# Attention probabilities turned by a plain transpose, their sums' reciprocals moved to the value sums, and the side jobs of the stage placed from one table

## What was changed

The turning becomes a transpose against the identity, so the probabilities stay unnormalised. The sums of all 36 units of a batch are kept; VectorE inverts twelve at a time, GpSimd widens these twelve columns to 32 equal columns each, TensorE transposes them (jobs rb0 to rb2), ScalarE copies the result to SBUF, and VectorE multiplies it in where it reads the value sums of a group of four heads. The two tables of slots and the slot numbers written in the loops become one table, PLACE, counted from the first slot of a batch's own round, with new numbers for nearly every job.

```diff
-POST_SLOT = {
-    "pj0": 9, "pj1": 13, "pj2": 15, "x1t0": 20, "x1t1": 21, "gate": 24,
-    "sg0": 26, "su0": 27, "sg1": 28, "su1": 29, "sct": 29, "sg2": 30, "su2": 31,
-    "sd0": 33, "sd1": 34, "sd2": 34,
+PLACE = {
+    "tap0_0": -65, "tap0_1": -56, "tap1": -57, "tap2": -55, "tap3": -52, "tap4": -48, "tap5": -50,
+    "tap6": -47, "tap7": -45, "tap8": -48, "tap9": -46, "tap10": -42, "tap11": -49, "tap12": -39, "pw00": -36,
+    "pw01": -36, "pw10": -34, "pw11": -34, "fold": -31, "dfa0": -30, "dfa1": -30, "dfb0": -29, "dfb1": -29,
+    "dfb2": -29, "unfold": -28, "rs1": -28, "scaled": -27, "st2": -25, "rs2": -24, "norm": -23, "xt0": -22,
+    "xt1": -20, "hb": -6, "q0": -19, "k0": -17, "q1": -15, "k1": -13, "v0": -16, "v1": -9, "v2": -6,
+    "rb0": 15, "rb1": 28, "rb2": 41, "pj0": 45, "pj1": 47, "pj2": 51, "st3": 52, "rs3": 52, "norm3": 55,
+    "x1t0": 57, "x1t1": 58, "gate": 60, "sc": 64, "sg0": 60, "su0": 61, "sg1": 61, "su1": 62, "sct": 69,
+    "sg2": 64, "su2": 65, "sd0": 66, "sd1": 67, "sd2": 69,
 }
-PRE_SLOT = {
-    "pw00": 0, "pw01": 1, "pw10": 2, "pw11": 3, "dfa0": 7, "dfa1": 8,
-    "dfb0": 10, "dfb1": 11, "dfb2": 12, "xt0": 17, "xt1": 17,
-    "q0": 18, "k0": 19, "q1": 20, "k1": 21, "v0": 22, "v1": 23, "v2": 25,
-}
...
-TAP_SLOT = [19, 20, 21, 22, 23, 24, 25, 26, 27, 29, 31, 32]
...
-        psum_row = sb("psum_row", [TT, RING])
-        prec = sb("prec", [TT, RING])
-        diag = sb("diag", [TT, RING, TT])
+        psum_row = sb("psum_row", [TT, UNITS])
+        prec = sb("prec", [TT, UNITS])
+        wide = sb("wide", [TT, GU * VP])
+        recT = sb("recT", [128, S])
...
-            def spread(b, u, par):
...
-                pool.tensor_tensor(diag[:, u % RING], ident[0:TT, 0:TT], prec[:, u % RING:u % RING + 1].broadcast_to([TT, TT]),
-                                   ALU.mult).then_inc(diag_done, 1)
...
+            def widen(b, u, par):
+
+                g = u // GU
+                pool.wait_ge(rec_done, NG * b + g + 1)
...
+                pool.tensor_tensor(wide[:].rearrange("p (u e) -> p u e", e=VP),
+                                   zero[0:TT, 0:GU * VP].rearrange("p (u e) -> p u e", e=VP),
+                                   prec[:, g * GU:(g + 1) * GU].unsqueeze(2).broadcast_to([TT, GU, VP]), ALU.add).then_inc(wide_done, 1)
...
-                pe.wait_ge(diag_done, n + 1)
                 for kt in range(NT):
-                    mm = pe.matmul(psT[0:TT, u % 2, kt * 128:kt * 128 + TT], prob[:, u % RING, kt * TT:(kt + 1) * TT],
-                                   diag[:, u % RING], start=True, stop=True)
+                    mm = pe.transpose(psT[0:TT, u % 2, kt * 128:kt * 128 + TT], prob[:, u % RING, kt * TT:(kt + 1) * TT],
+                                      ident[0:TT, 0:TT])
                 mm.then_inc(t_ready, 1)
...
+                elif kind == "rb":
+                    pe.wait_ge(wide_done, NG * b + n + 1)
+                    for qt in range(NT):
+                        mm = pe.transpose(bank[:, qt * TT:(qt + 1) * TT], wide[:, qt * QUAD * VP:(qt + 1) * QUAD * VP],
+                                          ident[0:TT, 0:TT])
...
+                elif kind == "rb":
+                    ge(act, o_read, NG * b + n)
+                    i = act.copy(recT[:], bank[:, 0:S])
...
-                dve.reciprocal(prec[:, u % RING:u % RING + 1], psum_row[:, u % RING:u % RING + 1]).then_inc(rec_done, 1)
+                dve.reciprocal(prec[:, g * GU:(g + 1) * GU], psum_row[:, g * GU:(g + 1) * GU]).then_inc(rec_done, 1)
...
-                dve.tensor_copy(oT[:, g, :], psO[:, 0, 0:S]).then_inc(o_read, 1)
+                dve.wait_ge(done[f"rb{g}"], b + 1)
+                dve.tensor_tensor(oT[:, g, :], psO[:, 0, 0:S], recT[:], ALU.mult).then_inc(o_read, 1)
```

More of the change, by code:

```diff
@@ L78, in _ @@
                     at = n
-POST_SLOT = {
-    "pj0": 9, "pj1": 13, "pj2": 15, "x1t0": 20, "x1t1": 21, "gate": 24,
-    "sg0": 26, "su0": 27, "sg1": 28, "su1": 29, "sct": 29, "sg2": 30, "su2": 31,
-    "sd0": 33, "sd1": 34, "sd2": 34,
-}
-PRE_SLOT = {
[3 rows of a table removed]
-}
-SLOT = {**POST_SLOT, **PRE_SLOT}
-ORDER = sorted(SLOT, key=lambda name: SLOT[name])
+PLACE = {
[8 rows of a table added]
+}
+TAPS = [f"tap{n + 1}" for n in range(2 * K - 2)]
+JOBS = [name for name in PLACE if name[:2] in ("pw", "df", "xt", "rb", "pj", "x1", "ga", "sg", "su", "sd")
+        or name in ("sct", "q0", "k0", "q1", "k1", "v0", "v1", "v2")]
+ORDER = sorted(JOBS, key=lambda name: PLACE[name] % UNITS)
 BANK = {name: n % 2 for n, name in enumerate(ORDER)}
 SPLIT = ["q0", "k0", "q1", "k1"]
-ON_ACT = {"dfa0", "dfa1", "dfb0", "dfb1", "dfb2", "xt0", "xt1", "x1t0", "x1t1", "gate", "v0", "v1", "v2"}
-TAP_SLOT = [19, 20, 21, 22, 23, 24, 25, 26, 27, 29, 31, 32]
+ON_ACT = {"rb0", "rb1", "rb2", "dfa0", "dfa1", "dfb0", "dfb1", "dfb2", "xt0", "xt1", "x1t0", "x1t1", "gate", "v0", "v1", "v2"}
 class Round:
@@ L110, in __init__, with due, batch, parity @@
         self.pre, self.post, self.conv, self.prev = pre, post, conv, prev
+    def due(self, slot, place):
+        q, at = divmod(place, UNITS)
+        return at == slot and (self.conv, self.pre, self.attn, self.post)[q + 2]
     def has(self, name):
-        return self.post if name in POST_SLOT else self.pre
-    def batch(self, name):
-        return self.b - 1 if name in POST_SLOT else self.b + 1
+        return self.due(PLACE[name] % UNITS, PLACE[name])
+    def batch(self, name, lag=0):
+        return self.b - (PLACE[name] + lag) // UNITS
+    def parity(self, name, lag=0):
+        return (self.par + (PLACE[name] + lag) // UNITS) % 2
     def before(self, name):
@@ L224, in phase1 @@
         t_ready, av_done = sem("t_ready"), sem("av_done")
-        rec_done, diag_done, pt_done = sem("rec_done"), sem("diag_done"), sem("pt_done")
+        rec_done, wide_done, pt_done = sem("rec_done"), sem("wide_done"), sem("pt_done")
         part1_done, part2_done, part3_done = (sem(n) for n in ("part1_done", "part2_done", "part3_done"))
@@ L352, in rstd, with last_part @@
                 return pool.tensor_tensor(rs[:], rs[:], mhalf[0:TT, :], ALU.pow)
-            def spread(b, u, par):
-                n = b * UNITS + u
-                pool.wait_ge(rec_done, n + 1)
-                ge(pool, t_ready, n - RING + 1)
-                pool.tensor_tensor(diag[:, u % RING], ident[0:TT, 0:TT], prec[:, u % RING:u % RING + 1].broadcast_to([TT, TT]),
-                                   ALU.mult).then_inc(diag_done, 1)
-            def last_part(r, name):
-                b, par, m = r.b + 1, 1 - r.par, SPLIT.index(name)
+            def widen(b, u, par):
+                g = u // GU
+                pool.wait_ge(rec_done, NG * b + g + 1)
+                if g == 0:
+                    ge(pool, ready[f"rb{NG - 1}"], b)
+                else:
+                    pool.wait_ge(ready[f"rb{g - 1}"], b + 1)
+                pool.tensor_tensor(wide[:].rearrange("p (u e) -> p u e", e=VP),
+                                   zero[0:TT, 0:GU * VP].rearrange("p (u e) -> p u e", e=VP),
+                                   prec[:, g * GU:(g + 1) * GU].unsqueeze(2).broadcast_to([TT, GU, VP]), ALU.add).then_inc(wide_done, 1)
+            def last_part(b, par, name):
+                m = SPLIT.index(name)
                 pool.wait_ge(part2_done, len(SPLIT) * b + m + 1)
@@ L369, in body @@
                 for s in range(UNITS):
[L370 to L395, removed]
+                    at = units(r, s, 3)
@@ new lines, in body @@
+                    if at is not None and at[1] % GU == GU - 1:
+                        widen(*at)
+                    for name in SPLIT:
+                        if r.due(s, PLACE[name] + 2):
+                            last_part(r.batch(name, 2), r.parity(name, 2), name)
+                    if r.due(s, PLACE["rs3"]):
+                        pool.wait_ge(st3_done, r.batch("rs3") + 1)
+                        rstd(mv3[:, :, 1], rs3).then_inc(rs3_done, 1)
+                    if r.due(s, PLACE["rs1"]):
+                        pool.wait_ge(st1_done, r.batch("rs1") + 1)
+                        rstd(mv1[:, :, 1], rs1).then_inc(rs1_done, 1)
@@ new lines, in body @@
+                    if r.due(s, PLACE["rs2"]):
+                        pool.wait_ge(st2_done, r.batch("rs2") + 1)
+                        rstd(mv2[:, :, 1], rs2).then_inc(rs2_done, 1)
+                    if r.due(s, PLACE["hb"]):
+                        b = r.batch("hb")
+                        ge(pool, done["pj2"], b - 1)
+                        pool.wait_ge(h_done, b + 1)
+                        pool.tensor_tensor(hb[:, r.parity("hb")], h[:], pjb[:].unsqueeze(1).broadcast_to([TT, NT, D]),
+                                           ALU.add).then_inc(hb_done, 1)
@@ L517, in body @@
                     for name in ORDER:
-                        if r.has(name) and SLOT[name] == s:
+                        if r.due(s, PLACE[name]):
                             job(r, name)
@@ L526, in exps @@
```

(87 more changed lines are left out.)

## The computation

```python
h = _L0_tok_ref(x, ...)          # depthwise conv (7 taps), pointwise, relu, pool by 2, real part of a 2-D FFT, layer norm
h = h + _L0_attn_ref(_layernorm(h), ...)
# attention, 12 heads of 16, 375 tokens:
attn = jnp.einsum('bhnd,bhmd->bhnm', q, k) * scale + pos_bias
attn = jax.nn.softmax(attn, axis=-1)
out = jnp.einsum('bhnm,bhmd->bnhd', attn, v).reshape(B, N, C) @ proj_w.T + proj_b
# shared part of the expert layer
shared = jax.nn.silu(hidden_states @ Ws_g.T) * (hidden_states @ Ws_u.T) @ Ws_d.T
```

## Where the time went without the edit

| | |
|---|---|
| time, median of 3 runs (lowest to highest) | 3162.17 us (3154.62 to 3168.26) |
| profiled execution, its time and span | 3142.65 us, 3140.8 us |
| TensorE busy in the whole span | 2612.4 us, 83% |
| VectorE, ScalarE, GpSimd busy | 1581.2 us (50%), 1198.5 us (38%), 1118.6 us (36%) |

### One profiled run, no edit

The page is one execution under the profiler, slowest core; times in us unless marked ns, Lnnn a source line. Parts: engine busy times, 40 slices in busy tenths (PEclk is TensorE's granted clock), DMA queues, the critical chain, the costliest instruction groups (busy, mean ns, idle before and its releaser), DMA issues. The chain is left out here.

```text
span 3140.8 us, 64327 instructions
## 1 busy us (share of the span) xinstructions
PE 2612.4 (83%) x19796; PEld 1999.9 (64%) x19797; DVE 1581.2 (50%) x5608; ACT 1198.5 (38%) x3167; POOL 1118.6 (36%) x1663
## 2 busy tenths in 40 slices
PE   2689999999999999962469999999858878767998
PEld 1467777777777777841345556666546666657998
DVE  3667767676777777536712222222236665641221
ACT  1466656565666666620501111111124444431111
POOL 0222222222222222300824555445256665641222
PEclk8799999999999999985689999999979998978999
DMA  2222222222222222200023333333310000015664
GB/s 98 47 42 50 50 51 50 51 50 51 50 51 50 51 50 43 44 23 0 1 64 77 76 76 73 72 75 76 87 19 24 28 31 27 27 38 165 176 172 131
DMA packets 137061, 189.89 MB, mean 60 GB/s; under 512 B 48733, under 2 KB 108982, under 8 KB 136513
## 3 DMA queue, kind: packets, MB, share of 16 engines
q1 hardware_dynamic: 79909, 146.42, 20.1%
q0 software_dynamic: 54848, 33.49, 5.6%
q10 hardware_dynamic: 2008, 6.53, 0.6%
HBM read 137.03 MB, written 49.93 MB: 60 GB/s over the span
## 5 line engine op out<-in xcount | busy, mean ns | idle before, releaser
L359 POOL TENSOR_TENSOR diag<-ident,prec 125x125 f32<-125x125 f32 x576 | 224.4, 390 | 920.7 <-DVE prec L657 763.3
L419 PE MATMUL psT<-diag,prob 125*125 125x125 f32 x3456 | 495.6, 280 | 2.3 <-ACT pT L538 2.2
L419 PEld LDWEIGHTS psT<-diag,prob 125*125 125x125 f32 x3456 | 452.6, 192 | 66.5 <-issue 56.4
L530 ACT ACTIVATE prob<-added,nmax 125x375 f32<-125x375 f32 x576 | 351.1, 610 | 127.1 <-DVE nmax L643 111.5
L538 ACT COPY pT<-psT 125x375 f32<-125x375 f32 x576 | 267.2, 464 | 248.0 <-PE psT L419 246.2
L1260 ACT ACTIVATE sg_sb<-psS 128x375 f32<-128x375 f32 x192 | 92.8, 483 | 594.3 <-PE psT L1223 594.3
L643 DVE CUSTOM_DVE_ANT_0 added<-psS,rel 125x375 f32<-125x375 f32 x384 | 209.8, 546 | 151.1 <-issue 144.6
L1283 DVE TENSOR_TENSOR hid<-sg_sb,psT 128x375 f32<-128x375 f32 x192 | 104.8, 546 | 345.7 <-ACT sg_sb L1260 345.7
L666 DVE SCALAR_TENSOR_TENSOR conv<-xin,wdw,conv 96x750 f32<-96x750 f32 x192 | 213.5, 1112 | 22.5 <-ACT conv L544 21.1
L1170 POOL DMA_INDIRECT h_dram<-yo,idx x96 | 191.9, 1999 | 28.2 <-issue 28.2
L1235 PE MATMUL psM<-wd_sb,hid 128*125 128x192 f32 x1152 | 190.3, 327 | 0.0
(11 more groups left out here) (306 smaller groups left out, 5397.6 us busy)
## 6 DMA issues: line engine op xcount, KB each, us to landing
wi<-in_wi_dram SPq DMA_DIRECT2D x56, 576.0 KB, 4.8
qk_dram<-qkp SPq DMA_DIRECT2D x32, 421.9 KB, 3.8
qst<-qk_dram SPq DMA_DIRECT2D x96, 140.6 KB, 6.5
kst<-qk_dram SPq DMA_DIRECT2D x96, 140.6 KB, 7.2
xr<-xs_dram SPq DMA_DIRECT2D x56, 194.0 KB, 4.1
wd_sb<-in_wd_dram SPq DMA_DIRECT2D x16, 576.0 KB, 7.0
xin<-in_x_dram SPq DMA_DIRECT2D x16, 567.0 KB, 6.8
wg_sb<-in_wg_dram SPq DMA_DIRECT2D x16, 384.0 KB, 3.8
```

Of the source, the lines that this page charges most:

```text
L359: pool.tensor_tensor(diag[:, u % RING], ident[0:TT, 0:TT], prec[:, u % RING:u % RING + 1].broadcast_to([TT, TT]), ALU.mult).then_inc(diag_ ...
L419: mm = pe.matmul(psT[0:TT, u % 2, kt * 128:kt * 128 + TT], prob[:, u % RING, kt * TT:(kt + 1) * TT], diag[:, u % RING], start=True, stop=True)
L530: act.activation(prob[:, u % RING, :], added[:, u % 3, :], ACT.Exp, bias=nmax[:, u % 3:u % 3 + 1], scale=-1.0, accum_out=psum_row[:, u % R ...
```

## Timing with the edit

Faster: a run takes 3.4% less time than it did.

The changed kernel takes 3,045.16 us (median of 4 runs, 3,036.22 to 3,057.66), 113 us less than the 3,158.39 us of the kernel before beside it; the ratio is 0.9658, 95% interval 0.963 to 0.9685. The profiled execution took 3,041.07 us.

The account below looks back on a forecast made before the run. TensorE was taken to bound the first stage. Its net saving of 10.8 us a batch, less 1.5 us lost, left 9.3 us, about 147 us in all, giving 3,015 us, range 2,960 to 3,085.

Parts of the forecast that it names:

- TensorE fills the time, and the turning shrinks from 0.82 to 0.48 us a unit: First stage: TensorE busy 72.19 of 78 us; turning probabilities by transpose saves 0.34 us a unit, 12.2 us a batch.
- TensorE's saved work, 10.8 us a batch: Turning's 12.2 us less 1.4 us for transposing widened reciprocals, per batch of 36 units; at most 173 us in 16 batches.
- 1.5 us a batch as lost: Allowance in the first stage for stretches passing to other engines and part of the wait before the transposes of y.
- The reciprocals taken from VectorE and the diagonals from GpSimd mostly should not show.: First stage: removing this work should mostly gain no time, with VectorE busy 55.86 us against TensorE's 72.19 of 78.
- The feared stalls of jobs packed into one slot: Rival: jobs wait for two banks, three 5.5 us stalls a batch, 16.5 us, about 3,250 us; chance of slower 0.04.
- the wait of 3.65 us: TensorE's wait ahead of the transposes of y, with slower matmuls behind (six records in 0.89 us); forecast to stay in part.
- 16 x 9.3 us: Forecast total gain: 9.3 us a batch left after the loss, over 16 batches, given as about 147 us.

## Looking back

### Why the prediction was right in its number and wrong in its reasons

The change took the kernel from 3,158 to 3,045 us, where 3,015 us within 2,960 to 3,085 had been forecast. The main cause is not one saving but three of about the same size, each measured on top of the one before and known to some 10 us:

- The new slots alone, with the order of the jobs on the two PSUM banks that follows from them: 3,119 us, 35 us less than the kernel before beside it.
- Reciprocals for twelve units at a time and no diagonals, with the turning still a matmul: 3,088 us, 31 us less.
- The turning as a transpose: 3,045 us, 43 us less.

The kernel before took 3,152 to 3,158 us beside these runs. In the profiles of these steps the load that begins the second stage comes 55, 29 and 39 us earlier. Slots and banks were not separated. The same arithmetic at the slots of before gave nothing:

| | old slots | new slots |
|---|---|---|
| arithmetic of before | 3,154 us (before) | 3,119 us (ratio 0.9904) |
| new arithmetic | 3,160 us (ratio 1.001; 30 of the 34 old jobs on their old bank) | 3,045 us (ratio 0.9658) |

So in these runs the new arithmetic paid only with the new slots. How much of that is the slots is open, as in the run of 3,160 us the other four jobs had changed their order and banks. Waits for the split of queries and keys, at two of these four, make 22.2 of the 56.1 us by which TensorE's waits grew in 624 us, by my estimate some 46 us in 16 batches of 80 us.

- **TensorE fills the time, and the turning shrinks from 0.82 to 0.48 us a unit.** This step held: six records became three, 0.49 us from first to last, and the clock in the steady stretch stayed at 0.96. With the turning alone put back to a matmul, TensorE waited for only 18.0 us of 624 us, so there it did set the pace.
- **The gain was put down to TensorE's saved work, 10.8 us a batch, with the slots as a term at the side.** This step failed. The transposes save TensorE 11.9 us a batch, 190 us in 16 batches, and gave 43 us: TensorE's waits rose from 18.0 to 68.2 us in 624 us, about 2.2 to 8.0 us a batch, and the granted clock there fell from 0.99 to 0.97. The other 66 us came from the slots and from the reciprocals and diagonals. With the new arithmetic at the old slots (3,160 us) the waits grew from 46.0 to 102.1 us in 624 us, which at 80 us a batch is 7.2 us a batch more, and the granted clock fell from 0.98 to 0.93 with them, about 3 us a batch of some 65 us of work. Together that is about what had been saved. VectorE's chains (normalisation, the split of queries and keys, fold, gated product) have the same work as before; that the shorter turning only lets TensorE reach their results sooner is argued, not shown by a run. The new slots spread the normalisation chain over five slots instead of three and begin it five slots earlier, and set the q and k jobs two slots apart. The wait for y, the end of that chain, fell from 25.7 us to 15.0 us in 624 us by the slots alone and to 7.7 us in the changed kernel, although its units are shorter.
- **"1.5 us a batch as lost" was the mis-sized term.** A batch became 6.7 us shorter (75.5 to 68.8 us between the stores of the gate scores), so 4.1 of the 10.8 us are lost, although slots and reciprocals brought some 4 us a batch of their own. The largest part is a wait that the new slots brought in: k1 runs two slots later than before, at 23 instead of 21, the slots are shorter, and the store and the twelve loads of stacked queries and keys no longer land before the first scores of the next batch. Those scores wait 3.4 us, or 4.9 us where the wait is put down to issue, and eight matmul records behind take 4.31 to 5.20 us instead of 2.69 us. With k0, q1 and k1 one to three slots earlier the kernel took 3,013 us, some 30 us less.
- **"The reciprocals taken from VectorE and the diagonals from GpSimd mostly should not show."** This failed too. At the new slots they do: with the turning alone put back the kernel took 3,088 us, with the reciprocals and diagonals of every unit put back as well 3,119 us, although TensorE then has the three jobs that turn the widened reciprocals less to do. TensorE's waits in 624 us were 18.0 and 32.8 us in these two, those for y alone 3.8 and 15.0 us.
- **The feared stalls of jobs packed into one slot** did not come with the new slots: the twelve transform matmuls (24 records) of one slot ran from 618.04 to 620.7 us without a gap. Where the longer list dealt the banks out anew at the old slots, the kernel took 3,210 us, instead of 3,160 us with 30 of the 34 old jobs on their old bank and two of the new ones moved by a slot.
- **Two slips.** Six transposes in 0.89 us behind the wait of 3.65 us are not slower each than three in 0.48 us; what ran slower stands behind them, a unit's turning at 698.82 us with 1.62 us instead of 0.82 us. And 16 x 9.3 us is 149 us, not 147.

The number was near by luck in part, as errors met: too little was taken off for new waits, and next to nothing was added for the waits that the new slots and the reciprocals removed. The Trainium skill, page "TensorE: Matmul & The Clock Gate", Part 4 (PE-mode transpose), says that the full clock doesn't engage for transposes. In this trace, where they stand among other matmuls, it did, and the measurement decides: three transposes took 0.49 us where the granted clock read 1.00 (603.04 us) and 0.86 us where it read 0.50 (677.02 us). From 624 to 702 us the granted clock was 0.96 with transposes and 0.98 with matmuls in their place, but TensorE also waited more with the transposes, so they need not be the reason of that difference.

### What to carry to other kernels

Where one engine is busy nine tenths of the time, work taken from it is worth only what the other engines' chains leave open (here 2.7 of 11.9 us a batch): sum the waits of that engine by batch before and after, and expect other engines' chains to take part of the saved time back; try whether an earlier start of them helps. A shorter round makes every transfer that has a fixed time late by as much, so check the last load that a round needs against its new length. Adding jobs to a list that shares buffers in turn changes who follows whom for all of them: keep the old assignment for the old jobs when you want to know what the new ones cost, and compare the two assignments job by job, as the order within a slot counts too.

### What the runs showed of the hardware that was not expected

- **An idle of a few microseconds costs more than itself.** Eight matmul records that take 2.69 us took 4.31 us behind an idle of 3.48 us and 5.20 us behind one of 5.44 us; 5.20 to 2.69 is nearly the two to one of the clock's levels (1.2 and 2.4 GHz). In the changed kernel:

```profile
676.66 0.57 PE L418 MATMUL psS<-kst,qst 96*125 96x375 bf16 x1 [5.44 <-issue]
677.02 0.86 PE L426 MATMUL psT<-ident,prob 125*125 125x125 f32 x3
677.67 5.20 PE L450 MATMUL psM<-conv,wpw 96*96 96x376 f32 x8
```

- **The clock fell late.** Around the idle of 3.48 us the granted clock read 1.00 from 599.3 to 602.8 us, while TensorE stood still, and 1.00 up to 604.2 us, then 0.50 from 604.3 to 607.6 us and 1.00 again. Around that of 5.44 us it read 1.00 from 671.3 to 675.9 us and 0.50 from 676.0 to 682.7 us; TensorE began again at 676.66 us. So most of the idle lay at the full clock, and the matmuls behind it ran at the lower one.
- **Three transposes in a row run at either clock level:** 0.86 us at 677.02 us, where the granted clock read 0.50, and 0.49 us at 603.04 us, where it read 1.00.
- **The wait by "issue" comes at every second batch,** 4 times in 624 us, and the loop over the rounds holds two batches in its body. It was 1.2 us each before (4.9 us in 4), 4.9 us in the changed kernel and 2.7 us (10.9 us in 4) with k0, q1 and k1 earlier and no wait for the load left. What the loop's turn costs by itself wasn't tried.
